# Wider products in a one-hot gather of a sparse attention

## The chip, the cores and the metric

The kernel runs on one core of one Trainium2 chip. The metric is the device time of one launch in microseconds, as the median of several executions; lower is better. A NeuronCore has TensorE (PE; PEld is its weight load), VectorE (DVE), ScalarE (ACT), GpSimd (POOL) and SyncE (SP), which issues DMAs. All of them run their own instruction lists and meet at semaphores.

## The reference, cut to what matters

A model of two layers on x (2 x 512 tokens x 256). Around the attention stand two feed-forward blocks with weights from a lookup table, then a Mamba-like block between two more feed-forward blocks. The change lies in the attention:

```python
q    = einsum('bsd,hd->bhs', x, Wq)          # 128 heads, one number per head and token
keys = einsum('bsd,hd->bhs', x, Wk)
v    = einsum('bsd,ed->bse', x, Wv)          # two numbers per head and token
k_idx = argsort(keys)                        # per head, over the 512 tokens
top_vals, bot_vals = v sorted by k_idx, the last 32 and the first 32
out_top = softmax(q * top_keys) @ top_vals   # and the same for bot
out = where(q > 0, out_top, out_bot)
return out @ Wo.T
```

So for each head the values of 32 + 32 tokens have to be fetched by index.

## The kernel before

**Tiling.** 64 heads are a set; two batches of two sets give n = 0 to 3. With the negated keys beside the keys, a set fills 128 partitions (64 heads x 2 signs). Step `keys` finds the 32 largest of each row on DVE with max8, find-index and match-replace. A token's index 0 to 511 is split in a high part a (16 values) and a low part b (32 values).

**The gather (L1557 to L1570).** After 32 x 32 transposes, values and one-hots lie like this. A partition is 32 x k + b, where k is one of four blocks of 32 rows and b is the low part of the index; g (0 to 31) is the row within the block. `V3` holds the values in three bf16 pieces whose sum is the f32 value, each [128 partitions, 2 components c x 16 high parts a x 32 rows g], with g innermost. `OHB` holds the one-hots of the low parts, [128 partitions, 4 blocks k x 32 picks j x 32 rows g], g innermost too. For each g one product with `OHB[:, :, :, g]` as weights (128 columns k, j) and `V3[:, :, :, g]` as moving operand (32 columns c, a) gives, on partition (k, j), the values of all 16 high parts. The three pieces add up in PSUM by `start` and `stop`. Both operands step over 32 bf16 elements from column to column. Afterwards `pick_values` (DVE, L1265) multiplies by the one-hot of the high part `OHA` and adds up (L1270), which leaves the picked value; copies at L1280 put it in `VM`, the weights of the weighted sum.

A call `gather(n, i)` handles 16 of the 32 rows g into one PSUM bank, 48 products of 32 columns. Two calls, (n, 0) in bank 6 and (n, 1) in bank 7, make a set; eight calls in the kernel.

**What surrounds it.** The order is written out by hand in `schedule()`: all engines walk the same list of steps and do what is theirs. The table `steps` puts the gathers between the steps `arg` (L1589: scores as products over 32 partitions), `pv` (L1601: weighted sums into 32 columns), projections (L1510), turns (L1519), `perm` (L1578) and `ot` (L1611: transposes of the sums). On ACT the exponentials (L930) follow `arg`, copies (L904, L905, L898) follow the projections, `lay` (L991) rearranges the transposed one-hot to `OHL`, from which four DMAs fill the blocks of `OHB`, and `cast` (L1002) rounds to the pieces of `V3`; POOL subtracts for the next piece (L729, L731). A gather waits for the DMAs of `OHB` (`onehot_in`) and the last piece (`v3_ready`). The next set's `cast` and the next fill of `OHB` wait until the second gather of this set is done; `values` on DVE and through it `VM` and `pv` wait for both.

**Names of the profile.** `U` is a large tensor that holds `OHB`, `V3`, `VM` and most of the attention's operands, `HT` lies over `OHL`, `VB` and others, `bank` is PSUM. A product of f32 operands shows as two records. The mean of such a record contains the time through the array; the rate is read from the distance between starts.

Of the kernel before, what the change touches and what calls it, by code (L numbers as in the profile page):

```python
# [24 lines left out]
G32 = 32  # L25
# [324 lines left out]
def program(nc, x, cst, gu_idx, down_idx, lut, w_ug, w_dn, su_ug, su_dp, ws_ug, ws_dp,  # L350
# [7 lines left out]
    with ctx:  # L358
# [70 lines left out]
        def part(n):  # L429
            cur[0] += n  # L430
            assert cur[0] <= USIZE, cur[0]
            return U[:, cur[0] - n:cur[0]]
# [39 lines left out]
        V3 = [part(S).bitcast(bf16) for _ in range(3)]  # L472
# [1009 lines left out]
        def _(pe):  # L1482
            def begin(*name):

                i, n = USES[name]
                if n > 1:
                    pe.wait_ge(bank_free[i], n - 1)
                return bank[i]

            def done(ins, *name):  # L1490
                ins.then_inc(bank_full[USES[name][0]], 1)
# [65 lines left out]
            def gather(n, i):  # L1557

                if i == 0:
                    pe.wait_ge(onehot_in, 64 * (n + 1))  # L1560
                    pe.wait_ge(v3_ready, n + 1)
                v3 = [v.rearrange("p (c a g) -> p c a g", c=2, a=16) for v in V3]
                ohb = OHB.rearrange("p (k j g) -> p g (k j)", g=G32, k=4)
                dst = begin("gat", n, i)
                for g in range(16):
                    gg = 16 * i + g
                    for k in range(3):
                        ins = nc.tensor.matmul(dst[:, g * 32:(g + 1) * 32], ohb[:, gg],  # L1568
                                               v3[k][:, :, :, gg], start=(k == 0), stop=(k == 2))
                done(ins, "gat", n, i)  # L1570

            def reorder(n):
# [76 lines left out]
            for kind, *at in SCHEDULE:  # L1649
                if kind == "front":  # L1650
                    front(*at)
                elif kind == "foldug":

                    i = at[0]
                    c, n = i // 4, i % 4
                    if i == 0:
                        pe.wait_ge(wug_in, 32)
                    dst = begin("foldug", i)
                    for k in range(KD):
                        ins = nc.tensor.matmul(dst[:, :], NHAD if (c and k) else HAD, WUGRAW[k][:, n * 512:(n + 1) * 512],  # L1660
                                               start=(k == 0), stop=(k == KD - 1))
                    done(ins, "foldug", i)
                elif kind == "folddn":

                    i = at[0]
                    if i == 0:
                        pe.wait_ge(wdn_in, 32)
                    dst = begin("folddn", i)
                    done(nc.tensor.matmul(dst[:, :], HAD, WDN[:, 2 * i:2 * i + 2, :].rearrange("p m n -> p (m n)"),
                                          start=True, stop=True), "folddn", i)  # L1670
# [6 lines left out]
                elif kind == "qt":  # L1677
                    queries(*at)
                elif kind == "gather":
                    gather(*at)  # L1680
                elif kind == "perm":
                    reorder(*at)
# [6 lines left out]
                elif kind == "oT":  # L1689
                    b = at[0]  # L1690
                    pe.wait_ge(oh_ready, SETS * (b + 1))
                    for k in range(2):
                        dst = begin("oT", b, k)
                        for t in range(T):
                            ins = nc.tensor.transpose(dst[:, t * P:(t + 1) * P], OH[:, t * D + k * P:t * D + (k + 1) * P], IDENT)
                        done(ins, "oT", b, k)
                elif kind == "conv":
                    b, c = at
                    dst = begin("conv", b, c)
                    for k in range(KD):  # L1700
                        ins = nc.tensor.matmul(dst[:, :], WIN[:, k, DI + c * P:DI + (c + 1) * P], XT[b][:, k, :],  # L1701
                                               start=(k == 0), stop=(k == KD - 1))
                    done(ins, "conv", b, c)
                elif kind == "dt":
# [4 lines left out]
                    dst = begin("dt", b)  # L1709
                    for t in range(T):  # L1710
                        for k in range(KD):
                            ins = nc.tensor.matmul(dst[:, t * NH:(t + 1) * NH], XT[b][:, k, t * P:(t + 1) * P],
                                                   WIN[:, k, DI + CONVC:DI + CONVC + NH], start=(k == 0), stop=(k == KD - 1))
                    done(ins, "dt", b)
                elif kind == "z":
                    b, t = at
                    dst = begin("z", b, t)
                    for k in range(KD):
                        ins = nc.tensor.matmul(dst[:, :], XT[b][:, k, t * P:(t + 1) * P], WIN[:, k, 0:DI],  # L1719
                                               start=(k == 0), stop=(k == KD - 1))  # L1720
                    done(ins, "z", b, t)
                elif kind == "G":
                    b = at[0]
                    pe.wait_ge(xc_ready, CT * (b + 1))
                    dst = begin("G", b)
                    for t in range(T):
                        ts = slice(t * P, (t + 1) * P)
                        ins = nc.tensor.matmul(dst[:, ts], XC[:, 4, ts], XC[:, 5, ts], start=True, stop=True)
                    done(ins, "G", b)
                    dst = begin("BT", b)  # L1730
                    for t in range(T):
                        ts = slice(t * P, (t + 1) * P)
                        ins = nc.tensor.transpose(dst[:, ts], XC[:, 4, ts], IDENT)
                    done(ins, "BT", b)
                elif kind == "xt":
                    b, t = at
                    dst = begin("xt", b, t)
                    for c in range(4):
                        ins = nc.tensor.transpose(dst[:, c * P:(c + 1) * P], XC[:, c, t * P:(t + 1) * P], IDENT)
                    done(ins, "xt", b, t)  # L1740
                elif kind == "cum":

                    b, i = at
# [3 lines left out]
                    dst = begin("cum", b, i)  # L1747
                    for j in range(2 * i, min(2 * i + 2, NCUM)):
                        col = C_CUM + j * P
                        ins = nc.tensor.matmul(dst[:, (j - 2 * i) * T * NH:(j - 2 * i + 1) * T * NH], CST[:, col:col + P], DTA,  # L1750
                                               start=True, stop=True)
                    done(ins, "cum", b, i)
                elif kind == "lev":
                    b, t, lv = at
                    copied(pe, "G", b)
                    dst = begin("lev", b, t, lv)
                    if lv:
# [3 lines left out]
                                          start=(t == 0 and lv == LEVELS - 1), stop=True, skip_group_check=True), "lev", b, t, lv)  # L1761
                elif kind == "off":

                    b, t = at
                    dst = begin("off", b, t)
                    copied(pe, "st", b, t - 1)
                    done(nc.tensor.matmul(dst[:, :], XC[:, 5, t * P:(t + 1) * P], ST[b][(t - 1) % 2],
                                          start=True, stop=True, skip_group_check=True), "off", b, t)
                elif kind == "st":
# [3 lines left out]
                    dst = begin("st", b, t)  # L1773
                    pe.wait_ge(w_ready, n + 1)
                    done(nc.tensor.matmul(dst[:, :], BT[b][:, t * P:(t + 1) * P], W[n % WBUFS], start=True, stop=True), "st", b, t)
                elif kind == "yT":
                    b, t = at
                    wait_yg(pe, b, t)
                    dst = begin("yT", b, t)
                    for c in range(4):  # L1780
                        ins = nc.tensor.transpose(dst[:, c * P:(c + 1) * P], XTOK[:, t, c * P:(c + 1) * P], IDENT)
# [64 lines left out]
```

## Time and profile before

| | us |
|---|---|
| median of 3 runs | 642.48 (640.56 to 643.64) |
| profiled execution | 645.73 |
| its span, first to last instruction | 643.9 |
| TensorE busy | 574.4 (89%) |
| VectorE busy | 397.1 (62%) |
| ScalarE busy | 212.4 (33%) |
| GpSimd busy | 188.8 (29%) |
| gathers, first and last product | 143.5 and 220.3 |

The attention of the four sets runs from about 113 to 270 us. The profile gives TensorE's granted clock as a share of 2.4 GHz: 1.00 is 2.4 GHz, 0.50 is 1.2 GHz. The page's row of it in 40 slices of 16 us shows sevens and eights where both levels occurred in a slice. Matmuls are pipelined; a busy share of PE near 1 says that products follow each other, not that the array is full.

### The profile page before, as it was taken

The numbers are of one execution on the slowest core, as the hardware profiler recorded it, in microseconds if no ns is written. First come the engines' busy times: TensorE is split into PE (matmuls) and PEld (weight loads), VectorE is DVE, ScalarE is ACT, GpSimd is POOL, SyncE is SP. The second block draws the span as 40 slices with busy tenths as digits, with TensorE's granted clock in tenths as the row PEclk, the third lists the DMA queues.
The fourth block names the chain that finished last, engine by engine and source line by source line (L and its number), as shares of the span: only waits on it lengthen the run. The fifth ranks groups of instructions, "written<-read, shape, count | busy, mean of one in ns | idle before, by whom it ended". The sixth has DMA issues, their size and how long they took to land.

```text
span 643.9 us, 7056 instructions
## 1 busy us (share of the span) xinstructions
PE 574.4 (89%) x2500; PEld 368.8 (57%) x2500; DVE 397.1 (62%) x715; ACT 212.4 (33%) x365; POOL 188.8 (29%) x177
## 2 busy tenths in 40 slices
PE   0689899599989989999999999996985997999997
PEld 0334357345535745678778865863322754668886
DVE  7978995999686476245364276536798656564220
ACT  0332100376575456512345055600323611212120
POOL 1100000432134230602924027327370654611000
PEclk9999999797997779999999999997988898999999
DMA  8500100000000000000200000000000000000000
GB/s 326 201 0 0 74 1 1 1 17 16 2 17 13 5 2 2 0 2 1 85 1 0 2 1 1 0 1 0 1 1 0 1 2 0 2 0 1 34 0 33
DMA packets 7106, 13.57 MB, mean 21 GB/s; under 512 B 2032, under 2 KB 5152, under 8 KB 6432
## 3 DMA queue, kind: packets, MB, share of 16 engines
q1 hardware_dynamic: 4480, 7.83, 3.6%
q10 hardware_dynamic: 2592, 5.30, 2.2%
q8 instruction: 20, 0.33, 0.2%
q14 instruction: 14, 0.11, 0.1%
HBM read 11.03 MB, written 1.05 MB: 19 GB/s over the span
## 4 chain that ended last, share of the span: by engine, by line
PE 70%; DVE 17%; ACT 5%; issue 5%; POOL 2%; DMA 1%; DVEq 0%; SPq 0%; POOLq 0%; ACTq 0%
PE bank L1554 20%; PE bank L1643 18%; PE bank L1510 5%; PE bank L1760 5%; PE bank L1568 4%; PE bank L1701 2%; PE bank L1589 2%; PE bank L1719 2%; DVE U L1113 2%; DVE XH L1153 2%; PE bank L1499 2%; DVE U L1120 2%; DVE U L1440 1%; ACT U L930 1%; PE bank L1660 1%
## 5 line engine op out<-in xcount | busy, mean ns | idle before, releaser
L780 POOL TENSOR_TENSOR U<-HT,U 128x512 f32<-128x512 f32 x54 | 59.5, 1124 | 76.3 <-DVE HT L1460 35.1
L794 POOL TENSOR_TENSOR RSTD<-VEPS,NHALF 128x4 f32<-128x4 f32 x12 | 14.0, 1166 | 189.2 <-DVE VEPS L1142 189.2
L1760 PE MATMUL bank<-U 128*128 128x512 f32 x96 | 50.5, 635 | 12.8 <-DVE bank L1373 4.9
L1643 PE MATMUL bank<-WDN,HT 128*128 128x256 f32 x256 | 56.6, 379 | 0.0
L1554 PE MATMUL bank<-XTH,WUGH 128*128 128x512 f32 x128 | 55.5, 434 | 0.0
L1305 DVE SCALAR_TENSOR_TENSOR HT<-bank,WSUG,SG 128x512 f32<-128x512 f32 x32 | 23.9, 750 | 48.4 <-PE bank L1554 39.7
L1643 PEld LDWEIGHTS bank<-WDN,HT 128*128 128x128 f32 x256 | 48.5, 190 | 7.9 <-issue 1.4
L1373 DVE TENSOR_TENSOR bank<-bank,U 128x512 f32<-128x512 f32 x54 | 37.6, 698 | 24.4 <-PE bank L1760 20.8
L1554 PE MATMUL bank<-XTL,WUGH 128*128 128x512 f32 x128 | 50.4, 394 | 0.0
L1554 PE MATMUL bank<-XTH,WUGL 128*128 128x512 f32 x128 | 50.3, 393 | 0.0
L1554 PE MATMUL bank<-XT,WGHOST 128*128 128x512 f32 (+1 forms) x96 | 43.0, 596 | 4.7 <-DVE WGHOST L1125 2.1
L1643 PE MATMUL bank<-WGHOST,HT 128*128 128x256 f32 (+1 forms) x192 | 44.6, 386 | 1.1 <-DVE HT L1301 1.1
L919 ACT ACTIVATE SG<-bank,WSUG 128x512 f32<-128x512 f32 x32 | 22.0, 686 | 71.0 <-PE bank L1554 66.6
L1643 PEld LDWEIGHTS bank<-WGHOST,HT 128*128 128x128 f32 (+1 forms) x192 | 35.2, 189 | 10.7 <-issue 6.3
L1198 DVE SCALAR_TENSOR_TENSOR X<-bank,X 128x512 f32<-128x512 f32 x20 | 13.8, 690 | 43.0 <-PE bank L1643 43.0
L1499 PE MATMUL bank<-CST,XH 128*128 128x128 f32 x96 | 15.3, 312 | 26.9 <-DVE XH L1153 26.9
L1760 PEld LDWEIGHTS bank<-U 128*128 128x128 f32 x96 | 17.7, 197 | 37.0 <-issue 29.2
L1510 PE MATMUL bank<-XT,U 128*128 128x512 f32 x64 | 36.9, 724 | 2.0 <-ACT XT L881 0.9
L1301 DVE TENSOR_TENSOR HT<-bank,SG 128x512 f32<-128x512 f32 (+1 forms) x24 | 16.4, 688 | 31.0 <-PE bank L1554 23.5
L1554 PEld LDWEIGHTS bank<-XT,WGHOST 128*128 128x128 f32 (+1 forms) x96 | 16.7, 179 | 30.4 <-issue 24.9
L915 ACT ACTIVATE SG<-bank 128x512 f32<-128x512 f32 (+1 forms) x24 | 14.4, 598 | 57.2 <-PE bank L1554 53.6
L1589 PE MATMUL bank<-U 32*128 32x512 f32 x128 | 28.2, 705 | 3.4 <-ACT U L905 3.3
(210 smaller groups left out, 1127.5 us busy)
## 6 DMA issues: line engine op xcount, KB each, us to landing
U<-in_w_ug ACTq DMA_DIRECT2D x2, 1024.0 KB, 11.2
U<-in_w_in SPq DMA_DIRECT2D x1, 1344.0 KB, 5.7
U<-in_gu_idx SPq DMA_DIRECT2D x1, 1120.0 KB, 14.5
X<-in_x SPq DMA_DIRECT2D x2, 512.0 KB, 14.3
WDN<-in_w_dn ACTq DMA_DIRECT2D x2, 512.0 KB, 13.8
U<-in_w_qkv SPq DMA_DIRECT2D x1, 1024.0 KB, 4.6
U<-HT SPq DMA_DIRECT2D x16, 64.0 KB, 2.0
CST<-in_cst ACTq DMA_DIRECT2D x1, 892.0 KB, 12.0
```

The source lines that it names most:

```text
L780: nc.gpsimd.tensor_tensor(W[n % WBUFS].rearrange("p (h c) -> p h c", c=HP), xd, ft.unsqueeze(2).to_broadcast([P, NH, HP]), ALU.mult).then_ ...
L919: ins = nc.scalar.activation(SG[u % 2][:, :], src[:, :], ACT.Silu, scale=WSUG16[:, M1 + m:M1 + m + 1])
L1301: ins = nc.vector.tensor_tensor(HT[b][0:rows, m, :], src[0:rows, :], SG[u % 2][0:rows, :], ALU.mult)
L1305: ins = nc.vector.scalar_tensor_tensor(HT[b][:, m, :], src[:, :], WSUG16[:, m:m + 1], SG[u % 2][:, :], ALU.mult, ALU.mult)
L1373: nc.vector.tensor_tensor(heads(src[:, :]), heads(src[:, :]), spread(FQ, lv - 1, t), ALU.mult).then_inc(freed, 1)
L1499: ins = nc.tensor.transpose(dst[:, t * P:(t + 1) * P], XH[:, t, k * P:(k + 1) * P], IDENT)
L1510: ins = nc.tensor.matmul(dst[:, :], WQKV[:, k, at * P:(at + 1) * P], XT[b][:, k, :], start=(k == 0), stop=(k == KD - 1))
L1554: ins = nc.tensor.matmul(dst[0:rows, :], w, xt, start=(t == 0), stop=(t == len(terms) - 1))
L1568: ins = nc.tensor.matmul(dst[:, g * 32:(g + 1) * 32], ohb[:, gg], v3[k][:, :, :, gg], start=(k == 0), stop=(k == 2))
L1589: done(nc.tensor.matmul(dst[:, :], AW[n % 2][heads, i * P:(i + 1) * P], QS[b][s][heads, :], start=True, stop=True), "arg", n, i, quad)
L1643: ins = nc.tensor.matmul(dst[:, i * D:(i + 1) * D], lhs(2 * j + i), rhs, start=(m == 0 and i == 0), stop=(m == last and i == 1), skip_grou ...
L1760: done(nc.tensor.matmul(dst[:, :], GM4[:, t, lv, :], W[n % WBUFS] if lv else XDT[b][:, t, :], start=(t == 0 and lv == LEVELS - 1), stop=Tr ...
```

## The change

A product takes as its moving operand not only the 32 value columns of its own row g but those of up to four rows g, g + 1, g + 2, g + 3: 128 columns, and 96, 64 and 32 for the last three rows of a call. It writes all of them into PSUM. Only the first 32 are meant for this row's one-hot. The columns behind them hold values picked with another row's one-hot; the products of the next row start there anew (`start` on its first piece overwrites) and leave the right ones, until row 16 has written its own. The result in the bank is the same. The number of products, their weights and the order of all steps stay.

```diff
-                v3 = [v.rearrange("p (c a g) -> p c a g", c=2, a=16) for v in V3]
+                v3 = [v.rearrange("p (ca g) -> p g ca", g=G32) for v in V3]
                 ohb = OHB.rearrange("p (k j g) -> p g (k j)", g=G32, k=4)
                 dst = begin("gat", n, i)
                 for g in range(16):
-                    gg = 16 * i + g
+                    gg, wide = 16 * i + g, min(4, 16 - g)
                     for k in range(3):
-                        ins = nc.tensor.matmul(dst[:, g * 32:(g + 1) * 32], ohb[:, gg],
-                                               v3[k][:, :, :, gg], start=(k == 0), stop=(k == 2))
+                        ins = nc.tensor.matmul(dst[:, g * 32:(g + wide) * 32], ohb[:, gg],
+                                               v3[k][:, gg:gg + wide, :], start=(k == 0), stop=(k == 2), skip_group_check=True)
                 done(ins, "gat", n, i)
```

The lists of DVE, ACT, POOL and SP are the same as before. On TensorE, around the first two gathers (set 0, steps (0, 0) of the table) the list before has one row for both calls, 96 products of 32 columns between the scores and the projections `v00` and `v01` of batch 1:

```order
L1510 MATMUL bank<-XT,U 128x512 x2
L1589 MATMUL bank<-U 128x512 x4
L1568 MATMUL bank<-U 128x32 x96
L1510 MATMUL bank<-XT,U 128x512 x4
L1589 MATMUL bank<-U 128x512 x4
```

and the changed kernel's list has in the same place, with all lines below the edit one further down:

```order
L1510 MATMUL bank<-XT,U 128x512 x2
L1590 MATMUL bank<-U 128x512 x4
L1569 MATMUL bank<-U 128x128 x39
L1569 MATMUL bank<-U 128x96 x3
L1569 MATMUL bank<-U 128x64 x3
L1569 MATMUL bank<-U 128x32 x3
L1569 MATMUL bank<-U 128x128 x39
L1569 MATMUL bank<-U 128x96 x3
L1569 MATMUL bank<-U 128x64 x3
L1569 MATMUL bank<-U 128x32 x3
L1510 MATMUL bank<-XT,U 128x512 x4
L1590 MATMUL bank<-U 128x512 x4
```

Nothing moved: the same 96 products stand in the same place, 78 of them now with 128 columns.

## Rows read from the trace of the kernel before

**Rows 1.** The page: TensorE's busy time and share; its granted clock in 40 slices.

```profile
PE 574.4 (89%) x2500; PEld 368.8 (57%) x2500; DVE 397.1 (62%) x715; ACT 212.4 (33%) x365; POOL 188.8 (29%) x177
...
PEclk9999999797997779999999999997988898999999
```

**Rows 2.** Chain of waits, 130 to 262 us: its shares, then start, length, work.

```profile
by line: PE bank L1568 21.2%; PE bank L1510 21.0%; PE bank L1589 11.1%; ACT U L930 6.7%; PE bank L1601 6.5%; PE bank L1643 4.3%; ACT HT L930 3.9%; PE bank L1611 3.2%; issue 2.9%; PE bank L1519 2.7%; ACT U L904 2.3%; ACT U L905 2.3%; PE bank
...
143.60 6.90 PE bank L1568 x96
150.50 5.55 PE bank L1510 x8
...
160.60 1.97 PE bank L1510 x4
...
165.98 3.52 PE bank L1568 x48
...
175.10 3.48 PE bank L1510 x4
...
188.76 1.09 PE bank L1611 x8
...
199.16 2.02 PE bank L1589 x8
...
206.25 3.26 PE bank L1510 x4
...
211.29 1.07 PE bank L1589 x8
...
220.95 2.01 PE bank L1589 x5
...
225.50 1.98 PE bank L1611 x8
```

**Rows 3.** The gather's own line L1568: duration in ns (min/median/max), starts, forms.

```profile
L1568 PE MATMUL bank<-U x384: 234/257/273, 143.5 to 220.3; 128*128 128x32 bf16 x192
```

**Rows 4.** Who waited for whom, 143 to 222 us: total, times, longest.

```profile
DVE HT L1265 <- PE bank L1568: 19.2, 6, 5.0
```

**Rows 5.** TensorE in two stretches: length, busy (count), granted clock, DMA.

```profile
144.20:154.40 10.20, 10.20 (x95) 0.50 0.00 0
...
154.40:174.90 20.50, 19.21 (x154) 1.00 0.06 14
```

**Rows 6.** Timeline of TensorE at 261 us: start, length, contiguous products of 512 columns.

```profile
261.26 0.39 PE L1554 MATMUL bank<-XTL,WGUH 128*128 128x512 f32 x1
...
262.18 0.39 PE L1554 MATMUL bank<-XTH,LOWS 128*128 128x512 f32 x1
```

**Rows 7.** ACT's groups, 143 to 226 us: out<-in, shapes, count, busy us, mean ns.

```profile
L930 ACT ACTIVATE HT<-bank 128x512 f32<-128x512 f32 x20 | 10.4, 605 | 3.2 <-PE bank L1589 3.2
L1002 ACT ACTIVATE U<-HT 128x1024 bf16<-128x1024 f32 x6 | 6.3, 1055 | 7.3 <-PE bank L1568 7.2
L991 ACT ACTIVATE HT<-HT 128x1024 bf16<-128x1024 bf16 x3 | 6.2, 2082 | 0.0
...
L1009 ACT ACTIVATE U<-bank 128x320 f32<-128x320 f32 x6 | 2.5, 458 | 0.4 <-PE bank L1611 0.4
```

**Rows 8.** Timelines of two starts after a wait: weight load, product.

```profile
188.76 0.14 PEld L1611 LDWEIGHTS bank<-CST,HT 128*128 128x128 f32 x1 [1.19 <-ACT U L1009]
...
188.76 0.33 PE L1611 MATMUL bank<-CST,HT 128*128 128x128 f32 x1 [0.96 <-ACT U L1009]
...
213.46 0.14 PEld L1568 LDWEIGHTS bank<-U 128*128 128x128 bf16 x1 [1.01 <-issue]
...
213.49 0.23 PE L1568 MATMUL bank<-U 128*128 128x32 bf16 x1
```

**Rows 9.** Timeline of ACT behind the second gather of set 1.

```profile
176.16 1.94 ACT L991 ACTIVATE HT<-HT 128x1024 bf16<-128x1024 bf16 x1
178.61 0.59 ACT L904 ACTIVATE U<-bank 64x512 f32<-64x512 f32 x1 [0.51 <-PE bank L1510]
```

## Prediction, made before the changed kernel ran

> **What bounds the kernel now.** I read first the page's busy shares and clock row, then the chain of waits over the attention phase, then the gather line by itself, then the clock windows and the ACT rows. TensorE is busy 89% of the span [rows 1]. The chain from 130 to 262 us holds the gather's products for 21.2% of 132 us, 28.0 us [rows 2]; the gather's own busy time is 384 products in 28 us, so all of it lies on the chain. Its first piece, gathers 0 and 1 of set 0, is 96 products in 6.90 us: 72 ns each [rows 2]. The readers behind it really wait: VectorE's `pick_values` stands idle 19.2 us for it [rows 4]. So whatever a gather product costs more or less goes into the end nearly one for one, until something else takes its place.
>
> The rate is odd in one way. Products come every 71 to 72 ns whether the granted clock is 1.2 or 2.4 GHz: the first piece runs mostly in the stretch 144.2 to 154.4, granted 0.50, that is 1.2 GHz; the ones at 165.9 and 171.5 run in 154.4 to 174.9, granted 1.00, that is 2.4 GHz [rows 5], and take 3.52 us for 48 in the row of 165.98 [rows 2], 73 ns each. Something other than the array's clock sets 72 ns. Both operands of such a product are read from SBUF with a step of 32 bf16, 64 bytes: `OHB` as weights, `V3` as moving columns. All other products of this kernel read both operands contiguously.
>
> **The change part by part.** Instructions are not added or removed: the 384 products stay [rows 3], each with its weight load, with the same weights. Of the 48 products of a gather call, 39 go from 32 to 128 columns, 3 to 96, 3 to 64, 3 stay at 32. The moving operand keeps its 64-byte step between neighbouring columns. DVE, ACT, POOL and SP run the same lists, and the outputs wait for the same last product. So two terms decide: (a) the price of a further column, (b) what the denser stream does to TensorE's clock.
>
> (a) No row shows a bf16 product with 128 strided columns. Bounds:
> - Below: contiguous moving columns. The products of 512 columns at L1554 start at 261.26 and, four later, 262.18: 230 ns each, 0.45 ns a column [rows 6]. 128 columns are then 58 ns, under the present 72 ns, and if nothing else changes they vanish behind it: cost 0. It can't be below zero, since weights and count stay.
> - Above: the whole 72 ns is the price of the 32 moving columns, 2.2 ns each. A 128-column product is 284 ns, and a call is 39 x 284 + 3 x (213 + 142 + 71) = 12.35 us in place of 48 x 71 = 3.41 us: 8.94 us more, 71.6 us over 8 calls.
> - Between, from TensorE itself: the gather that starts at 213.46 comes after a wait. Its weight load ends at 213.60, its product at 213.72 (213.49 + 0.23), 0.12 us later. The same pair of the contiguous f32 form at 188.76 ends 0.19 us apart, of which 0.11 is its 128 columns twice (8 products in 1.09 us [rows 2]), leaving 0.08 for the pipe [rows 8]. So 32 strided columns took some 0.04 us, 1.2 ns each: an estimate from one pair. 128 columns are then 154 ns, 96 are 115, 64 are 77; a call grows by 39 x 83 + 3 x 44 + 3 x 6 = 3.4 us, 8 calls by 27 us.
> - Between, from ScalarE: the step L991 (`lay`) reads 1024 bf16 with the same 64-byte step and takes 1.94 us where nothing disturbs it [rows 9]; L1002 (`cast`) reads 1024 f32 contiguously in 1.06 us [rows 7]. The fixed part of an ACTIVATE follows from 512 columns in 605 ns and 320 in 458: 0.77 ns a column and about 0.2 us fixed [rows 7]. L991 is thus (1.94 - 0.19) / 1024 = 1.71 ns a column, against 0.85 for L1002. A step onto a new 64 bytes at every element costs a reader twice its pace here.
>
> I take 1.71 ns. It is the only row in which the same pattern stands beside a contiguous one of the same length, it lies between TensorE's own 1.2 and 2.2, and with it the present rate is explained: 32 columns are 55 ns, plus a switch between products, near the 72 ns that no clock changes. A 128-column product is then 219 ns, 96 are 164, 64 are 109, 32 stay at 71. One call: 39 x 219 + 3 x (164 + 109 + 71) = 9.57 us, less 3.41 = 6.17 us. Eight calls: **+49.3 us**. The weight load of the next product hides behind the longer stream, as it mostly does now.
>
> The Trainium skill (Advanced Engine Details and Errata, SBUF Cachelines) says that SBUF lines are 16 bytes, that it takes two hits on a line to absorb the memory's latency, and that an access pattern which meets a new line every time pays. By that rule neither form of the gather hits a line twice, since neighbouring columns stay 64 bytes apart and the new form puts the columns that would share a line (neighbouring groups) into the outer loop. The pace of L991 above agrees with it; whether TensorE pays likewise no row shows.
>
> Do others hide it? While a gather runs, DVE waits for it for much of the time [rows 4]; the waits of PE on ACT's exponentials follow PE's own products and only shift. I count no cover.
>
> (b) The clock. Granted 0.50 stands in 144.2 to 154.4, 174.9 to 178.3, 198.8 to 202.2, 205.6 to 209.1 and 215.9 to 229.5: each begins in or right after a gather, while stretches filled with f32 products stay at 1.00, one of each shown in [rows 5]. A stream that occupies the array more may keep 2.4 GHz. What follows the gathers would then shrink on the chain [rows 2]: 8 records of L1510 5.55 to 3.9 (four take 1.97 at 2.4 GHz), 3.48 to 1.97, L1589 2.02 to 1.07, L1510 3.26 to 1.97, L1589 2.01 to 1.07, L1611 1.98 to 1.09: 7.2 us in all. Not all of it reaches the end: behind the piece at 175.10, ACT is busy with L991 until 178.10 and starts L904 at 178.61 [rows 9], so 0.5 of the 1.5 us counts; with the same at 206.25 some 5.7 us are left. Against it, what of the first gather still runs at 1.2 GHz would need twice 58 ns for 128 columns, 116 ns: if that is half of its 6.1 us there, 26 products pass in place of 42, and the 16 that are left take 1.1 us. Net at most **-4.6 us**.
> With 1.71 ns a column the array gets 128 columns in 219 ns, 0.58 a nanosecond against 0.45 now: hardly denser. So I book the clock's gain at 0 in my forecast and keep -4.6 for the low side.
>
> **Sum.** The profiled execution took 645.7 us (span 643.9); 645.7 + 49.3 = 695.0. It lies 3.2 us above the median 642.48 of the runs, so against that median: 642.5 + 49.3 = 691.8, **692 us**.
>
> **Rivals.**
> 1. *A strided column costs TensorE 1.2 ns or less* (the pair at 213.46 speaks for it, that it is one pair and that its load may overlap differently speaks against): +27 less up to 4.6, 665 to 670 us. With just double the contiguous pace, 0.9 ns, 115 ns a product: a call gains 39 x 44 + 3 x 15 = 1.8 us, 14 us in all, 652 to 657.
> 2. *The columns are free and the clock stays up: faster.* The mechanism: the limit of 72 ns is the weight load or the issue of instructions, and 128 columns at 58 ns hide inside it, while the products after the gathers run at 2.4 GHz. For it: `LDWEIGHTS` reads 128 elements, each on a line of its own, within those 72 ns, 0.56 ns an element; if the moving side reads as fast, 128 columns are 72 ns and cost nothing. Against it: the weight side may read several at once, and the slow pair at 213.46. Price: -4.6, 638 us. It decides the sign as long as a 128-column product costs less than 72 + 4600 / (8 x 39) = 87 ns, or 0.68 ns a column. Without the clock's help it is 642.5, no change.
> The Trainium skill (TensorE: Matmul & The Clock Gate, Back-to-back issue gap) gives about 81 ns per product for sustained pairs of load and 128-column product; by that figure, an estimate, 312 x 9 ns = 2.8 us would be lost and 4.6 won, 641 us. The present 72 ns for 32 columns is near it, which keeps this rival alive.
> 3. *The full 2.2 ns a column:* +71.6, 714 us.
> 4. *The change does not do what it says:* the built order shows products of 128, 96, 64 and 32 columns, so this is closed.
>
> **How the numbers follow.** Forecast, 1.5 to 1.9 ns a column: 0.42. Rival 1 at 1.2 ns: 0.19, at 0.9 ns or so: 0.08. Rival 2: 0.24, of which 0.15 with the clock's gain and 0.09 without enough of it. Rival 3: 0.07. The likeliest case gives the time, 692; its own range is 682 to 700 (1.5 ns is 192 ns a product and 40 us, 1.9 ns is 243 and 57). Since rival 2 holds 0.24, the range must reach down into it: 638 to 706. That leaves out rival 3, about half of the fast cases, and the tails, some 2 in 10. Faster by over 0.5% (about what a measurement of this kernel can tell from no change) 0.16, within 0.5% 0.12 (rival 2 without the clock and the low end of 0.9 ns), slower 0.72.
>
> **What would show it.** In the changed profile: the gather's line at 2.4 GHz should take 9.6 us for 48 products, 19 us for the first pair of calls; 3.5 us would mean free columns, 5.3 to 5.6 half pace, 6.8 the 1.2 ns. The mean length of a `MATMUL` of 128 columns there should be some 150 ns above that of 32 columns. DVE's wait at L1265 for the gather should grow from 19.2 us by 40 or more. The granted clock after gathers should still fall to 0.50; if it stays at 1.00 and L1510's four records behind the second gather of set 1 take 1.97 us, part (b) was the larger term. I would be wrong by sign if the moving read keeps pace with one line in 0.56 ns, as the weight side's read might.

## The result: 9.4% slower, and the profile after

The changed kernel takes 702.88 us (median of 4 runs, 701.28 to 703.24) against 642.38 us (4 runs, 640.56 to 643.64); the ratio is 1.0939 with a 95% interval of 1.0908 to 1.0971. The profiled execution took 703.24 us with a span of 701.4 us, 57.5 us more than the span before. TensorE is as busy in share as before, 58.8 us more in time, and the clock row shows sixes and fives where [rows 1] has sevens and nines:

```profile
PE 633.2 (90%) x2500; PEld 397.4 (57%) x2500; DVE 397.8 (57%) x715; ACT 211.9 (30%) x365; POOL 188.6 (27%) x177
...
PEclk9999999867759665699999999999899899999999
```

The chain of waits from 130 to 320 us holds the gathers again, all of them, and behind each the piece that follows (start, length, work). L1569, L1590, L1602 are L1568, L1589, L1601 of before:

```profile
143.62 20.37 PE bank L1569 x96
163.99 5.47 PE bank L1510 x8
...
179.38 10.22 PE bank L1569 x48
189.60 2.02 PE bank L1590 x8
191.62 1.87 PE bank L1602 x8
193.49 10.25 PE bank L1569 x48
203.74 3.59 PE bank L1510 x4
...
208.71 2.09 PE bank L1590 x8
210.80 1.67 PE bank L1602 x8
...
225.70 10.27 PE bank L1569 x48
...
239.71 10.25 PE bank L1569 x48
...
257.36 20.40 PE bank L1569 x96
```

In the kernel before, the pieces that answer to those at 179.38 to 193.49 are:

```profile
165.98 3.52 PE bank L1568 x48
169.50 1.07 PE bank L1589 x8
170.57 1.00 PE bank L1601 x8
```

Against these and [rows 2]: the two calls of set 0 take 20.37 us where they took 6.90, a single call 10.22 to 10.27 where it took 3.52. The six pieces of gathers add up to 81.8 us; before, 28.0. That is 53.7 of the 57.5 us.

The rest lies in the pieces behind: L1590 takes 2.02 us at 189.60 where it took 1.07, L1602 1.87 us at 191.62 where it took 1.00, and from the projections at 203.74 to those at 212.46 the chain takes 8.72 us where it took 7.29. With smaller ones at 235.96 to 253.38 these differences add up to 3.6 us. TensorE in two stretches of the changed kernel (length, busy with count, granted clock, DMA):

```profile
184.80:212.10 27.30, 25.91 (x109) 0.50 0.04 11
167.70:184.80 17.10, 15.81 (x66) 1.00 0.07 16
```

The granted clock is 0.50, that is 1.2 GHz, through all of 184.8 to 212.1: the second half of one call, the whole next one and what lies between and behind them. Over the attention, from 141 us until its last weighted sums, the mean falls from 0.83 (first line, the kernel before) to 0.71 (second, the changed one):

```profile
141.00:262.00 121.00, 111.25 (x776) 0.83 0.04 9
```

```profile
141.00:320.00 179.00, 169.76 (x779) 0.71 0.03 6
```

The groups of L1569 by shape (count, busy us, mean ns of one) and DVE's wait for them:

```profile
L1569 PE MATMUL bank<-U 128*128 128x128 bf16 x312 | 73.6, 410 | 0.1
...
L1569 PE MATMUL bank<-U 128*128 128x96 bf16 x24 | 5.7, 358 | 0.0
...
L1569 PE MATMUL bank<-U 128*128 128x64 bf16 x24 | 4.4, 302 | 0.0
L1569 PE MATMUL bank<-U 128*128 128x32 bf16 x24 | 3.0, 250 | 0.0
```

```profile
DVE HT L1265 <- PE bank L1569: 74.4, 8, 13.4
```

From 32 to 64, 96 and 128 columns a product grows by 52, 56 and 52 ns: 1.6 to 1.75 ns a column. The distance of starts says the same: after a product of 128 columns the next starts 231 ns later, after one of 32 columns 70. A straight line through both is 17 ns and 1.67 ns a column. The clock hardly enters: the median distance behind 128 columns is 233 ns in the stretches at 2.4 GHz and 230 ns in those at 1.2 GHz. DVE waits 74.4 us for the gathers where it waited 19.2 [rows 4].

### The profile page after: what moved, and what is told of

Same layout as the page of the kernel before. It is cut to its first block, busy times and chain, and to the rows that moved or that the text cites. A ratio compares the mean times of both kernels' runs of the same rounds, so it can differ in the third digit from the quotient of the medians.

```text
span 701.4 us, 7056 instructions
## 1 busy us (share of the span) xinstructions
PE 633.2 (90%) x2500; PEld 397.4 (57%) x2500; DVE 397.8 (57%) x715; ACT 211.9 (30%) x365; POOL 188.6 (27%) x177
## 4 chain that ended last, share of the span: by engine, by line
PE 75%; DVE 13%; ACT 5%; issue 4%; POOL 2%; DMA 0%; DVEq 0%; SPq 0%; POOLq 0%; ACTq 0%
PE bank L1554 22%; PE bank L1644 16%; PE bank L1569 12%; PE bank L1510 5%; PE bank L1761 5%; PE bank L1590 2%; PE bank L1702 2%; PE bank L1720 2%; DVE XH L1153 2%; PE bank L1499 2%; PE bank L1602 2%; DVE U L1113 1%; DVE U L1440 1%; ACT U L930 1%; PE bank L1661 1%
## 5 line engine op out<-in xcount | busy, mean ns | idle before, releaser
L1569 PE MATMUL bank<-U 128*128 128x128 bf16 (+3 forms) x384 | 82.1, 390 | 0.1
L1569 PEld LDWEIGHTS bank<-U 128*128 128x128 bf16 x384 | 55.1, 149 | 32.8 <-issue 5.9
L1554 PE MATMUL bank<-XTH,WUGH 128*128 128x512 f32 x128 | 55.5, 434 | 0.0
L1554 PE MATMUL bank<-XTL,WUGH 128*128 128x512 f32 x128 | 50.4, 394 | 0.0
L1554 PE MATMUL bank<-XTH,WUGL 128*128 128x512 f32 x128 | 50.3, 393 | 0.0
L1554 PE MATMUL bank<-XT,WGHOST 128*128 128x512 f32 (+1 forms) x96 | 44.3, 615 | 3.9 <-DVE WGHOST L1125 2.1
L1198 DVE SCALAR_TENSOR_TENSOR X<-bank,X 128x512 f32<-128x512 f32 x20 | 13.8, 690 | 43.7 <-PE bank L1644 43.6
L1554 PEld LDWEIGHTS bank<-XT,WGHOST 128*128 128x128 f32 (+1 forms) x96 | 17.4, 185 | 30.2 <-issue 26.9
```

The lines of the kernel that those rows point to most:

```text
L1554: ins = nc.tensor.matmul(dst[0:rows, :], w, xt, start=(t == 0), stop=(t == len(terms) - 1))
L1569: ins = nc.tensor.matmul(dst[:, g * 32:(g + wide) * 32], ohb[:, gg], v3[k][:, gg:gg + wide, :], start=(k == 0), stop=(k == 2), skip_group_ ...
```

## Experiments

Theory A: TensorE pays 1.67 ns for each moving column that lies 64 bytes from its neighbour in SBUF, the on-chip memory that holds the operands. Rival B: the width or the overwriting in PSUM costs. For the 71 ns of before: the strided weight load (W), the moving read (A1), or the issue of instructions (I). For the clock, theory C: columns that flow fast keep 2.4 GHz, slow ones do not.

### Reading without steps

In `move_contig_128` the changed kernel reads other values of V3 than the reference needs, side by side:

```diff
-                                               v3[k][:, gg:gg + wide, :], ...
+                                               V3[k][:, gg * 32:(gg + wide) * 32], ...
```

> The changed kernel with the moving operand read contiguously (128 neighbouring columns of V3 in place of columns 64 bytes apart); weights, counts, widths and PSUM writes stay, the values picked are not the right ones. Theory A (TensorE's read of the moving operand meets a new 64 bytes at every column and takes 1.67 ns for each): a 128-column product falls from 231 ns to between 56 and 81 ns, a gather call from 10.3 us to 3.0 to 4.0 us, the kernel to 636 to 645 us. Rival B (the width itself costs: writing 128 columns to PSUM three times, overwriting others): it stays near 231 ns and 703 us. On the clock: if array activity raises it, the granted clock after the gathers is 1.00 and the kernel comes out below 642 us by up to 5; if not, it stays at 0.50 there.

Measured: 635.39 us (633.10 to 640.41) against 645.49 of the kernel before beside it, ratio 0.9878, interval 0.9813 to 0.9942; a little lower than either range above. Its chain, the projections behind the first two calls on TensorE, and TensorE over the attention:

```profile
162.98 3.12 PE bank L1569 x48
...
168.16 3.18 PE bank L1569 x48
```

```profile
147.96 3.68 PE L1510 MATMUL bank<-XT,U 128*128 128x512 f32 x8
```

```profile
141.00:262.00 121.00, 109.54 (x824) 0.96 0.03 8
```

A call of 48 takes 3.12 us in place of 10.25, 64 ns a product, with the same widths, the same counts and the same overwriting. Rival B falls: all of the 53.7 us come from the step between columns. And the granted clock is 0.96 here against 0.83 before (1.00 in every gather), as theory C has it for this kernel; the projections at 147.96 take 3.68 us where [rows 2] has 5.55. The span of the profiled execution is 12.0 us shorter than before (10.1 us by the medians). From the first gather to the next feed-forward block (first piece of L1554) it is 109.3 us against 117.4, 8.1 us less: 3.1 us of that are the calls, 0.4 us each, and 5.0 the work between and behind them. The other 3.9 us lie ahead of the first gather (1.7) and behind the attention (2.2), where nothing was changed.

The three others take the kernel before (32 columns) and read only V3, only the weights, or both side by side, again with values that are not the reference's:

```diff
-                        ins = nc.tensor.matmul(dst[...], ohb[:, gg], v3[k][:, :, :, gg], ...)
+ move_contig_32          ins = nc.tensor.matmul(dst[...], ohb[:, gg], V3[k][:, gg * 32:(gg + 1) * 32], ...)
+ weight_contig_32        ins = nc.tensor.matmul(dst[...], OHB[:, gg * P:(gg + 1) * P], v3[k][:, :, :, gg], ...)
+ both_contig_32          ins = nc.tensor.matmul(dst[...], OHB[:, gg * P:(gg + 1) * P], V3[k][:, gg * 32:(gg + 1) * 32], ...)
```

> The kernel before with only the moving operand read contiguously (32 columns a product; values picked are not the right ones). Theory A1 (moving read and a fixed part of 17 ns set the 71 ns): the product falls well below 71 ns, to some 30 to 60, a call of 48 from 3.4 to 1.5 to 2.9 us. Rival W (the strided weight load sets the 71 ns): it stays at 65 to 71 ns and 642 us.

> The kernel before with only the weights of the gather read contiguously (values picked are not the right ones). Theory A1 (moving read sets the pace): stays at 65 to 71 ns a product. Rival W (strided weight load sets it): falls to 30 to 60 ns.

> The kernel before with weights and moving operand of the gather both read contiguously. If strided reads set the 71 ns (A1 or W), the product falls to 25 to 55 ns; if the issue of instructions sets it (rival I), it stays near 71 ns, since there are as many instructions as before.

One single call of each from its chain, in this order, then the weight loads of the three, in the same order (ns: min/median/max):

```profile
168.87 3.10 PE bank L1568 x48
```

```profile
168.14 2.84 PE bank L1568 x48
```

```profile
164.45 1.30 PE bank L1568 x48
```

```profile
L1568 PEld LDWEIGHTS bank<-U x384: 137/168/189, 142.2 to 215.9; 128*128 128x128 bf16 x192
```

```profile
L1568 PEld LDWEIGHTS bank<-U x384: 94/114/126, 142.1 to 212.4; 128*128 128x128 bf16 x192
```

```profile
L1568 PEld LDWEIGHTS bank<-U x384: 94/96/105, 143.5 to 206.5; 128*128 128x128 bf16 x192
```

| 32 columns, step of | weights | moving | ns from product to product | span us |
|---|---|---|---|---|
| before | 64 bytes | 64 bytes | 71 | 643.9 |
| move_contig_32 | 64 bytes | none | 61 to 63 | 636.1 |
| weight_contig_32 | none | 64 bytes | 57 | 632.5 |
| both_contig_32 | none | none | 25 | 629.6 |

So rival I falls, 25 ns is possible with the same instructions. A1 and W are both half right: the 61 to 63 ns of `move_contig_32` lie between the two ranges, the 57 ns of `weight_contig_32` in that of W, and neither theory alone gives both. Each strided side alone holds a product at 57 to 63 ns, and both together at 71. The 57 ns of the moving side are 32 x 1.67 = 53 and 4 more. So most of the 17 ns beside the columns in the line above may come from the strided weights; no run reads 128 strided columns with contiguous weights. The times (median 638.68 of 8 runs; 634.35 and 631.43 in one run each) are 7, 11 and 14 us under the 645.49 of the kernel before beside them. For both_contig_32 the 8 calls are some 17 us shorter and the span only 14: there the chain passes through other work, ACT's L991 at 4.4% among it.

### The step and the width

`step4_128` and `step8_128` keep 128 columns and take them 8 and 16 bytes apart (values again not the reference's); `width_64` is the changed kernel with two rows g a product:

```diff
-                                               v3[k][:, gg:gg + wide, :], ...
+ step4_128                                     V3[k][:, gg % 4:gg % 4 + (32 * wide - 1) * 4 + 1:4], ...
+ step8_128                                     V3[k][:, gg % 8:gg % 8 + (32 * wide - 1) * 8 + 1:8], ...
-                    gg, wide = 16 * i + g, min(4, 16 - g)
+ width_64           gg, wide = 16 * i + g, min(2, 16 - g)
```

> The changed kernel with the columns of the moving operand 4 bf16 (8 bytes) apart in place of 32 (64 bytes); widths and counts stay, values picked are not the right ones. If what costs is a new SBUF line of some 16 bytes at every column, two columns share a line here and a 128-column product takes near the contiguous 64 ns. If any step over 1 costs the same (rival), 231 ns.

> The same with columns 8 bf16 (16 bytes) apart. By the line of 16 bytes every column meets a new one: 231 ns a product as with 64 bytes. If the price grows with the distance, or begins only at 32 or 64 bytes: less, 64 to 150 ns.

> The changed kernel with at most two rows g a product (64 columns, 64-byte step, right values). Theory A (17 ns and 1.67 ns a column): 124 ns a product, a call of 48 in 5.8 us against 3.4, 8 calls +19 us; with the clock's loss after the calls between 0 and 3.7 us: 662 to 668 us. Rival (cost by width and overwriting, not linear): another value than 124 ns.

A call of 48 from each chain, in this order:

```profile
166.62 5.51 PE bank L1569 x48
```

```profile
177.73 10.33 PE bank L1569 x48
```

```profile
169.46 5.91 PE bank L1569 x48
```

| 128 columns (64 in the last) | bytes from column to column | ns from product to product | time us |
|---|---|---|---|
| move_contig_128 | 2 | 64 | 635.39 |
| step4_128 | 8 | 120 to 123 | 652.57 (one run) |
| step8_128 | 16 | 234 | 699.46 (one run) |
| after | 64 | 231 | 702.88 |
| width_64 | 64 | 125 | 667.07 |

Two columns on 16 bytes halve the price, 16 bytes apart cost as much as 64. `step8_128` has one step through all its columns where the changed kernel's pattern has two, so the form of the pattern is not what costs. My expectation for 8 bytes, near the contiguous 64 ns, missed. A price for each stretch of 16 bytes met, whatever lies in it, fits: 128 columns in 64 stretches at 1.67 ns are 107 ns, and 17 more is 124. Steps between 8 and 16 bytes were not run. `width_64` is at its 124 ns too; its ratio to before is 1.0366 (1.0346 to 1.0386). The 16 bytes are the line of the Trainium skill (Advanced Engine Details and Errata, SBUF Cachelines), which also has it that two hits on a line absorb the latency. The run with 8 bytes does not show that, it still took almost twice the contiguous time.

In `step4_128` the gathers of the chain add up to 43.6 us, 15.6 more than before, but from the first gather to L1554 the kernel takes 126.9 us, only 9.5 more than before. Some 6.1 us came back between and behind the calls. Its clock over the attention is 0.96 as well:

```profile
141.00:280.00 139.00, 127.00 (x826) 0.96 0.03 7
```

### Versions with the right values

`layout_32` and `layout_128` let VectorE's transposes write VB with the 32 columns of a row g side by side, for the kernel before and the changed one (shown for the changed one); V3 follows, since it is made element by element:

```diff
-                vb = VB.rearrange("p (c a g) -> p c a g", c=2, a=16)
+                vb = VB.rearrange("p (g c a) -> p c a g", c=2, a=16)
-                v3 = [v.rearrange("p (ca g) -> p g ca", g=G32) for v in V3]
+                v3 = [v.rearrange("p (g ca) -> p g ca", g=G32) for v in V3]
```

> The kernel before with the right values: the transposes on VectorE write VB, and so V3, with the 32 columns of a row g side by side, so the moving operand of 32 columns is contiguous; the weights keep their 64-byte step. If the gain of the run that only read V3 contiguously is real (products of 61 ns in place of 71, 636.1 us of span) and VectorE writes columns 64 bytes apart at no price: 636 to 640 us. Rival: VectorE's strided write costs it as the strided read costs TensorE, its transposes grow from 0.65 to over 1 us each, and part of the gain goes: 640 to 645.

> The changed kernel with that layout: products of up to 128 columns, all contiguous, right values. Theory A (read of the moving operand): 64 ns a product as in the run with the wrong values, clock mostly at 1.00 after the gathers, 632 to 639 us, 65 us below the changed kernel. Rival B (width as such): 700 us.

`layout_32`: 640.81 us, ratio 0.9943 (0.9924 to 0.9961). `layout_128`: 639.57 us, ratio 0.9915 (0.9889 to 0.9941). Both beat before; which is ahead stays open, as the intervals overlap. The first lies where the rival on VectorE had it, the second just above its range of 632 to 639. So 128 columns side by side undo the whole loss of 60 us, with the right values. The rival on VectorE was right about the transposes. Their group before and in layout_128 (count, busy us, mean ns):

```profile
L1254 DVE STREAM_TRANSPOSE HT<-U 128x512 f32<-128x512 f32 x8 | 5.2, 682 | 0.1
```

```profile
L1254 DVE STREAM_TRANSPOSE HT<-U 128x512 f32<-128x512 f32 x8 | 8.5, 1140 | 0.1
```

682 ns became 1140, 3.3 us more in eight, for writes 128 bytes apart (32 f32). VectorE's L1241 grew too, from 1528 to 2011 ns, four times. Both may hold layout_128 back against move_contig_128, but the ratios of the two to before overlap in their intervals, and no run took it apart.

`layout_both_32` and `layout_both_128` also lay the weights side by side. ScalarE's rearrangement and the four DMAs go; four ScalarE copies of 32 partitions write `OHB` directly:

```diff
-                    nc.scalar.activation(OHL.rearrange("p (j g) -> p j g", g=G32), OHT.rearrange("p (g j) -> p j g", g=G32),
-                                         ACT.Copy).then_inc(onehot_laid, 1)
+                    ohb = OHB.rearrange("p (g k j) -> p g k j", g=G32, k=4)
+                    for k in range(4):
+                        heads = slice(32 * k, 32 * k + 32)
+                        nc.scalar.activation(ohb[heads, :, k, :], OHT[heads, :].rearrange("p (g j) -> p g j", g=G32),
+                                             ACT.Copy).then_inc(onehot_laid, 1)
...
-                ohb = OHB.rearrange("p (k j g) -> p g (k j)", g=G32, k=4)
+                ohb = OHB.rearrange("p (g kj) -> p g kj", g=G32)
```

> Both operands contiguous, 32 columns, right values: the one-hots are laid as [row g, block, pick] by four ScalarE copies of 32 partitions in place of one ScalarE rearrangement and four DMAs. Products of 25 ns as with the wrong values, 1.4 us a call against 3.6: 17 us of TensorE less than before. The array is emptier and the clock may fall more. Expected 628 to 636 us. Rival: the four copies take 1.1 us each on ScalarE, 9 us more of it in all, stand in front of the projections' copies and give back more than half: 636 to 642.

> The same with up to 128 columns. Products of 56 to 60 ns (3 us a call) against 25 ns at 32 columns: 13 us more of TensorE in all. If the clock decides (theory C: wide streams keep 2.4 GHz in the attention), it wins 5 to 8 us of that back and ends 5 to 8 us behind layout_both_32; if the clock gave back all (rival), the two would be equal.

`layout_both_32`: 640.20 us, ratio 0.9944 (0.9925 to 0.9962). The rival came true: the sixteen copies stand at the head of its chain's shares, while the gathers have gone down to 3.0%.

```profile
by line: ACT U L986 11.3%; PE bank L1584 10.2%; issue 8.7%; PE bank L1505 8.5%; ACT U L920 7.0%; PE bank L1596 6.6%; PE bank L1638 5.1%; ACT HT L920 3.1%; PE bank L1563 3.0%; DVE HT L1249 2.9%; ACT U L894 2.7%; DVE HT L1236 2.7%; PE bank L1
```

```profile
L986 ACT ACTIVATE U<-HT 32x1024 bf16<-32x1024 bf16 x16 | 16.8, 1053 | 0.5 <-DVE HT L1239 0.2
```

`layout_both_128`: 652.83 us, ratio 1.0130 (1.0111 to 1.0149), 12.6 us behind its sister, where 5 to 8 were expected. It has the copies' cost and longer gathers again: its six pieces of gathers add up to 23.8 us on the chain, where 8 calls at 25 to 27 ns a product are some 10. That is about the whole difference by TensorE's own time, though the paths differ: only 4.0 us of gathers stand on the sister's chain. Nothing of the clock's gain that I expected is seen here. On its chain ScalarE's copies follow the first two calls, ahead of the projections' copies (L894, L895) that the next scores wait for:

```profile
147.82 5.73 PE bank L1564 x96
...
154.59 1.04 ACT U L986
...
155.66 1.06 ACT U L986
...
156.74 1.05 ACT U L986
...
222.03 7.75 PE bank L1564 x96
```

```profile
141.00:262.00 121.00, 99.51 (x734) 0.84 0.00 1
```

The granted clock over the attention is 0.84, as in layout_both_32, although the products are contiguous and 128 columns wide. TensorE is busy for only 99.5 of the 121 us, against 109.5 in `move_contig_128`. So theory C does not hold here; whether the idle stretches or something else makes the difference is open. The run also shows what the clock does to a contiguous product: the next one starts 56 ns after 128 columns at 2.4 GHz and 107 ns at 1.2 GHz (medians; most of the pair at 222.03), where the strided one of the changed kernel needs 230 to 233 ns at both.

`layout_split_64` takes up to 64 columns, both sides contiguous, and gives two of the four copies to GpSimd, with waits of GpSimd for its own earlier work:

```diff
+                elif kind == "lay":
...
+                    for k in (2, 3):
+                        heads = slice(32 * k, 32 * k + 32)
+                        nc.gpsimd.tensor_copy(ohb[heads, :, k, :], OHT[heads, :].rearrange("p (g j) -> p g j", g=G32)).then_inc(onehot_laid, 1)
```

> A version meant to beat both: both operands contiguous, right values, up to 64 columns, and the four copies that lay the one-hots shared, two on ScalarE and two on GpSimd. Products of 25 to 32 ns (1.5 us a call against 3.6); ScalarE's part is 2.1 us a set as before the change (1.94), so the 4.2 us that stood in the chain of layout_both_32 is halved: 628 to 637 us. Rival: GpSimd's copies take 2 us or more each and come last: 637 to 645.

Measured: 635.15 us (632.55 to 637.47), ratio to before 0.9852 (0.9811 to 0.9892): 1.5% faster than before, and well below the changed kernel. One call from its chain, the copies on GpSimd and on ScalarE:

```profile
195.65 1.49 PE bank L1582 x48
```

```profile
L814 POOL COPY U<-HT 32x1024 bf16<-32x1024 bf16 x8 | 8.3, 1041 | 5.7 <-PE bank L1582 2.7 <-DVE HT L1257 2.6
```

```profile
L1004 ACT ACTIVATE U<-HT 32x1024 bf16<-32x1024 bf16 x8 | 8.4, 1054 | 4.8 <-DVE HT L1257 4.7
```

31 ns a product with 64 columns, and 1.04 us a copy on GpSimd, beside ScalarE's.

## Why the prediction came out as it did

**What bounds the kernel** held: the gathers grew by 53.7 us on the chain and the span by 57.5. No other work hid any of it, so to count no cover was right.

**The price of a column** was right in kind, and the term came out 9% larger. I took 1.71 ns from ScalarE's L991; measured are 1.67 on TensorE. That the two are so near is in part luck: no run shows that both engines pay for the same reason. The step that was mis-sized is the product's time from it: 219 ns for 128 columns is the columns alone, and leaves out what I had allowed beside the 55 ns of 32 columns to reach 72, some 17 ns. With it the product is 231 ns, the term 53.7 in place of 49.3 us.

**What the present 71 ns are** was right only in part. I read them as 55 ns of moving columns and a switch. The runs showed two causes of about the same size, the strided weights (61 to 63 ns alone) and the strided columns (57 alone). The term hardly hung on it, as 128 columns alone are 214 of the 231 ns. That the weight load hides behind a longer product was argued only: no run has 128 strided columns with contiguous weights.

**The estimate of 1.2 ns** from the pair at 213.46 is refuted. Its sum also slipped: 8 records of L1611 in 1.09 us are 136 ns each, not 110, and with 136 the same pair gives some 2.1 ns a column. Measured is 1.67, between the two, so the pair does not settle the price.

**The clock** was the step that failed. I booked 0, with -4.6 us on the low side and nothing on the high side. It cost 3.6 us of the 3.8 that the gathers leave: the calls became three times as long, and 1.2 GHz spread from stretches of 3.4 to 13.6 us over 184.8 to 212.1 and others, with scores and weighted sums between the calls inside them. I had looked only at what denser columns might win and not at what longer stretches at 1.2 GHz would lose, though the row at 144.2 showed such a stretch.

**The rivals.** 1 and 3 are excluded by 231 ns; 3 at 284 ns was nearer than the free columns. 2 failed by its first condition (87 ns a product), and its reasoning from the weight side, 128 elements on lines of their own within 72 ns, does not carry over to the moving side. Its second half was near: with contiguous columns and the other steps unchanged the clock stays up, 0.96 over the attention in `move_contig_128`, and some 5 us come back beside the shorter calls. In `layout_both_128` it is 0.84 and they do not. The pace behind this rival's estimate of 641 us was not met either: a product of 128 contiguous columns takes 64 ns with strided weights and 56 with contiguous ones at 2.4 GHz, less than that estimate has.

**The time**, 702.9, lies in the range near its upper end, and just above the 682 to 700 of the likeliest case. The forecast was 11 us low: 4.4 are the price, 3.8 the clock and what goes with it, and the other 3 come in because the profiled execution of before ran 3.3 us over its median.

## What to carry to other kernels

Before widening a product, look at the byte step between its moving columns: at 16 and at 64 bytes each column cost 1.67 ns here, at either clock, at 8 bytes about half of that, and the width that should have come free cost 53.7 us. Lay the operand so that the columns of one product are neighbours; here its writer could do so for 0.5 us a transpose, 3.3 us in all, and the 60 us were back. Even so the wide product won nothing clear over the narrow one (639.57 and 640.81 us). A row of another engine with the same access pattern gave the price within 3% before any run, in this one case.

## What was not expected of the hardware

- A strided weight load and a strided moving read hold a product of 32 columns at 61 and 57 ns alone and at 71 together; with neither it is 25 ns. The weight load's record falls from 168 ns (move_contig_32) to 114 (weight_contig_32) and 96 ns (both_contig_32).
- Steps of 16 and of 64 bytes cost the same (234 and 231 ns for 128 columns), a step of 8 bytes 120 to 123.
- A product of 128 columns 64 bytes apart takes 233 ns at 2.4 GHz and 230 at 1.2 GHz; with both operands contiguous it takes 56 and 107.
- The granted clock over the attention is 0.71 with 128 columns 64 bytes apart, 0.83 with 32, and 0.96 with 128 columns that are contiguous or 8 bytes apart and all else as it was. In the changed kernel it is 0.71 although TensorE is busy for 169.8 of 179 us. With both operands contiguous and ScalarE's copies in between it is 0.84 at both widths.
- VectorE's 32 x 32 transposes of 128x512 f32 take 1140 ns where they write elements 128 bytes apart and 682 where they write side by side.
